# Spectral layer of a four-layer kernel: the skip operand scaled without an offset, and the first two output couples scaled before the second states are copied

### What is the reference?

```python
def _layernorm(x, axis=-1, eps=1e-05):
    m = jnp.mean(x, axis=axis, keepdims=True)
    v = jnp.var(x, axis=axis, keepdims=True)
    return (x - m) / jnp.sqrt(v + eps)

def _L1_attn_ref(x, Wa_w, ..., WC_w, WC_b, D_skip, ln_w, ln_b):
    residual = x
    xn = _layernorm(x, ln_w, ln_b)
    a = gamma * jnp.tanh(xn @ Wa_w.T + Wa_b)
    a_hat = jnp.fft.fft(a, axis=-1)
    a_hat = a_hat * jax.nn.sigmoid(2.0 * (1.0 - jnp.maximum(jnp.abs(a_hat), 1e-08)))
    u_hat = jnp.fft.fft(xn @ WB_w.T + WB_b, axis=-1)
    # h[t] = a_hat[t] * h[t-1] + u_hat[t], by an associative scan over t
    h = jnp.real(jnp.fft.ifft(h_hat, axis=-1))
    return h @ WC_w.T + WC_b + D_skip * residual
...
x = x + _layernorm(_L1_attn_ref(_layernorm(x), ...))     # the spectral layer
x = x + _layernorm(_L1_ffn_ref(_layernorm(x), ...))      # the SwiGLU layer
```

### What does the change do?

The skip's diagonal is scaled by 1/D-centring on the input side too: beside its mean over the output channel, each entry has `(D_skip[column] - mean(D_skip))/D` taken off, so that a constant added to all channels of a row of X gives nothing. X is then scaled by rstd alone, with `ACT.Copy` in place of `ACT.Identity` with a bias, and POOL computes no offset for it. On ACT, `gate_nyquist(1)` moves behind the last `copy_x0T`, and `scale_even(0)` and `scale_even(1)` move ahead of `take_h(1, ...)` and of the table load.

```diff
             def centre_weights():
+                row = by[:, 0, :, :].rearrange("p q m -> p (q m)")
+                nc.vector.bn_stats(w_stats[:, 3, :], skip_w[:, :])
+                dve.drain()
+                nc.vector.bn_aggr(w_moments[:, 3, :], w_stats[:, 3, :])
+                dve.drain()
+                nc.vector.tensor_scalar(row, skip_w[:, :], w_moments[:, 3, 0:1], 1.0 / D, ALU.subtract, ALU.mult)
                 nc.vector.tensor_tensor(skip_w[:, :], skip_w[:, :], ident, ALU.mult)
                 dve.drain()
                 weights = (skip_w[:, :], WCT[:, :], out_b[:, 0:D])
...
-                for n, src in enumerate(weights):
-                    last = nc.vector.tensor_scalar(src, src, w_moments[:, n, 0:1], None, ALU.subtract)
+                nc.vector.scalar_tensor_tensor(skip_w[:, :], skip_w[:, :], w_moments[:, 0, 0:1], row, ALU.subtract, ALU.subtract)
+                for n, src in enumerate(weights[1:]):
+                    last = nc.vector.tensor_scalar(src, src, w_moments[:, n + 1, 0:1], None, ALU.subtract)
                 last.then_inc(centred, 1)
+                dve.drain()
...
             def invert_skip(k):
-                nc.gpsimd.tensor_tensor(rstd0[:, k, :], ve0[:, k, :], minus_half[:, 0:PER], ALU.pow)
-                pool.drain()
-                nc.gpsimd.tensor_tensor(offset0[:, k, :], rstd0[:, k, :], minus_mean[:, 0, k, :], ALU.mult).then_inc(inverted0, 1)
+                nc.gpsimd.tensor_tensor(rstd0[:, k, :], ve0[:, k, :], minus_half[:, 0:PER], ALU.pow).then_inc(inverted0, 1)
...
-            def normalise_x0(k):
+            def scale_x0(k):
                 act.wait_ge(inverted0, k + 1)
                 act.wait_ge(turned, 2 * (COUPLES + k) - 2)
                 for j in range(PER):
-                    last = nc.scalar.activation(xn[:, k % 2, j, :], X[:, PER * k + j, :], ACT.Identity, scale=rstd0[:, k, j:j + 1],
-                                                bias=offset0[:, k, j:j + 1])
+                    last = nc.scalar.activation(xn[:, k % 2, j, :], X[:, PER * k + j, :], ACT.Copy, scale=rstd0[:, k, j:j + 1])
                 last.then_inc(xn_act, 1)
...
-            normalise_x0(0)
+            scale_x0(0)
             for k in range(COUPLES):
-                if k == COUPLES - 2:
-                    gate_nyquist(1)
                 if k < COUPLES - 1:
-                    normalise_x0(k + 1)
+                    scale_x0(k + 1)
                 copy_x0T(2 * k), copy_x0T(2 * k + 1)
                 if k == 1:
                     take_h(0, 0), take_h(0, 1)
+            gate_nyquist(1)
+            scale_even(0), scale_even(1)
             take_h(1, 0), take_h(1, 1)
             nc.scalar.preload_act_table(ACT.Silu)
             swiglu = swiglu_scalar(act)
             for k in range(COUPLES):
-                scale_even(k)
+                if k >= 2:
+                    scale_even(k)
                 if k >= AHEAD:
                     swiglu.step(k - AHEAD)
```

More of the change, by code:

```diff
@@ L1669, in spectral_and_swiglu_layers @@
     ve0, rstd0, ve, rstd, offset = (sb(f"s3_{x}", [P, COUPLES, PER]) for x in ("ve0", "rstd0", "ve", "rstd", "offset"))
-    ve2, rstd2, offset0 = (sb(f"s3_{x}", [P, COUPLES, PER]) for x in ("ve2", "rstd2", "offset0"))
-    w_stats, w_moments = sb("s3_w_stats", [P, 3, 6]), sb("s3_w_moments", [P, 3, 2])
+    ve2, rstd2 = (sb(f"s3_{x}", [P, COUPLES, PER]) for x in ("ve2", "rstd2"))
+    w_stats, w_moments = sb("s3_w_stats", [P, 4, 6]), sb("s3_w_moments", [P, 4, 2])
     xn, xnT = sb("s3_xn", [P, 2, PER, D]), sb("s3_xnT", [P, 4, T])
```

### What did one profiled run look like?

How to read it: one execution, slowest core, us unless ns; L and a number is a source line. 1 busy time by engine, 2 the same in 40 slices (tenths; PEclk the granted TensorE clock), 3 DMA queues, 4 the chain that set the end, 5 groups by cost and what they waited for, 6 DMA issues and landing times. The chain is left out here.

```text
span 1444.4 us, 35007 instructions
## 1 busy us (share of the span) xinstructions
PE 1242.2 (86%) x10568; PEld 818.2 (57%) x10568; DVE 1117.3 (77%) x3540; ACT 946.2 (66%) x1895; POOL 619.5 (43%) x834
## 2 busy tenths in 40 slices
PE   5857775999999999999987999999999576778996
PEld 3533332445555445445436888888888332556885
DVE  6878767989888888989815788888887758857773
ACT  7857663777777777778773656555556487626663
POOL 5778763344443344434332232322322460046764
PEclk9979985899999999999997999999999787788999
DMA  8004553022222122212100000000000000000111
GB/s 223 2 25 147 200 178 108 27 68 71 74 69 66 57 64 67 74 62 71 43 2 1 1 1 1 1 0 0 0 1 1 1 1 1 1 1 1 38 33 47
DMA packets 49425, 66.04 MB, mean 46 GB/s; under 512 B 6451, under 2 KB 38966, under 8 KB 49334
## 3 DMA queue, kind: packets, MB, share of 16 engines
q1 hardware_dynamic: 49334, 64.94, 14.2%
HBM read 40.28 MB, written 23.86 MB: 44 GB/s over the span
## 5 line engine op out<-in xcount | busy, mean ns | idle before, releaser
L1039 DVE TENSOR_REDUCE a_neg<-bank 128x1 f32<-128x512 f32 (+3 forms) x768 | 409.9, 595 | 57.6 <-PE bank L922 47.2
L902 PE MATMUL bank<-Q,K 51*128 51x256 bf16 (+3 forms) x1024 | 171.2, 306 | 16.9 <-DMA Q<-a_shiftT 14.7
L909 PE MATMUL bank<-K,Q 48*128 48x512 bf16 (+3 forms) x1024 | 165.7, 313 | 18.3 <-DVE bank L1032 9.6
L922 PE MATMUL bank<-maskb,identb 64*128 64x128 bf16 x2048 | 147.2, 223 | 0.0
L922 PEld LDWEIGHTS bank<-maskb,identb 64*128 64x128 bf16 x2048 | 113.8, 99 | 36.5 <-issue 5.7
L902 PEld LDWEIGHTS bank<-Q,K 51*128 51x128 bf16 x1024 | 54.0, 94 | 109.4 <-issue 23.6
L1313 ACT ACTIVATE e_G<-bank 128x512 f32<-128x512 f32 x112 | 65.4, 599 | 73.6 <-PE bank L1268 73.6
L909 PEld LDWEIGHTS bank<-K,Q 48*128 48x128 bf16 x1024 | 56.8, 95 | 83.8 <-DVE a_neg L1039 48.0
L1283 PEld LDWEIGHTS bank<-down,e_H 128*128 128x128 f32 x768 | 93.1, 191 | 4.0
L1348 POOL TENSOR_TENSOR X<-X,e_z 128x512 f32<-128x512 f32 (+1 forms) x16 | 24.6, 1538 | 163.3 <-DVE e_z L1466 163.3
L1013 ACT ACTIVATE q_rest<-bank 128x384 f32<-128x384 f32 (+1 forms) x192 | 73.7, 458 | 29.3 <-PE bank L902 29.3
(11 more groups left out here) (316 smaller groups left out, 3249.8 us busy)
## 6 DMA issues: line engine op xcount, KB each, us to landing
qk_parts<-q_parts SPq DMA_DIRECT2D x16, 768.0 KB, 5.1
v_ones<-q_v SPq DMA_DIRECT2D x16, 432.0 KB, 5.7
V<-v_ones SPq DMA_DIRECT2D x16, 432.0 KB, 5.5
Q<-qk_parts SPq DMA_DIRECT2D x64, 96.0 KB
K<-qk_parts SPq DMA_DIRECT2D x64, 96.0 KB
X<-in_x SPq DMA_DIRECT2D x8, 512.0 KB, 6.9
Q<-qk_parts SPq DMA_DIRECT2D x64, 64.0 KB
K<-qk_parts SPq DMA_DIRECT2D x64, 64.0 KB
```

What stands on the lines that cost most here:

```text
L902: return nc.tensor.matmul(bank_of(("score", g, 2 * k + x, 0))[:, at:at + wide], K[rows, p, h // 2, kt * P:(kt + 1) * P], Q[rows, p, h // 2 ...
L909: return nc.tensor.matmul(bank_of(("max", g, 2 * k + x, 0))[:, at:at + wide], Q[rows, mp, h // 2, qt * P:(qt + 1) * P], K[rows, mp, h // 2 ...
L922: return nc.tensor.matmul(bank_of(("max", g, 2 * k + x, 0))[:, at:at + P], identb[rows, n, :], maskb[rows, n, :], start=False, stop=(n == 1))
L1039: nc.vector.tensor_reduce(out=neg[:, 1 - p, qt, x, pair:pair + nh], in_=bank_of(("max", g, 2 * k + x, 0))[:, 0:nh * wide].rearrange("p (h ...
```

### How long did it take before?

| | before |
|---|---|
| time, median of 3 (us) | 1437.56 (1437.06 to 1444.46) |
| the profiled execution's time / span (us) | 1446.1 / 1444.4 |
| PE busy | 1242.2 us, 86% |
| DVE busy | 1117.3 us, 77% |
| ACT busy | 946.2 us, 66% |
| POOL busy | 619.5 us, 43% |
| granted TensorE clock, mean | 0.925 |
| stretch 1234 to 1257 us: PE / DVE / ACT busy (us of 23) | 14.30 / 18.44 / 21.95 |
| stretch 1257 to 1264 us: PE / DVE / ACT busy (us of 7) | 6.71 / 6.52 / 0.15 |
| stretch 1264 to 1272 us: PE / DVE / ACT busy (us of 8) | 7.49 / 3.49 / 1.07 |

### What did the forecast say?

ACT's skip scaling and copies set the pace first, then a chain from states(1) through output(3) to DVE's statistics. Output(3) 7.7 us earlier plus 0.8 us by the clock gave 8.5 us off: 1429 us, range 1424.5 to 1434.

### Faster or slower?

Change in run time: -0.72%.

| | before | after |
|---|---|---|
| time, median of 9 runs each (us) | 1438.63 (1437.06 to 1444.46) | 1430.70 (1426.17 to 1435.69) |
| ratio of after to before | | 0.9928, 95% interval 0.9907 to 0.9950 |
| span of the profiled execution (us) | 1444.4 | 1424.1 |
| ACT busy / POOL busy (us) | 946.2 / 619.5 | 940.1 / 618.8 |
| A: first skip scaling to the end of the last skip copy (us) | 40.47 | 35.54 |

By the ratio the kernel is 0.72% faster, about 10.4 us of 1438.6 (7.2 to 13.4 by the interval). The two medians are 7.9 us apart, which is 0.55% and lies within that interval. The two profiled spans differ by 20.3 us; that is not the size of the change. 7.8 us of it had arisen before the spectral layer's first statistics (1138.5 and 1130.7 us from the start), where the programs do the same.

What follows compares the result with a forecast made beforehand.

Steps and rivals of the forecast that it cites:

- The scaling: ACT's skip scaling without bias: estimated 0.7 us per couple off, about 5 us over eight couples; output(2) begins near 1252.5 us.
- The late sigmoid: ACT's sigmoid behind all skip copies, about 1.7 us later: carry(1) ends near 1259.3, not 1257.65; states(1) still start 4.4 us earlier.
- Output(3) was to begin 7.7 us sooner: On PE, output(3) follows states(1) at once, the bank being free: 1259.3 plus 7.8 is 1267.1 instead of 1274.84.
- Output(3) was to gain 0.8 us by the clock: On PE, with no idle time before it, output(3) may run faster than its 6.6 us; 0.8 us counted.
- The gain was to reach the end: DVE bounds the couples after output(3), so the shift should reach the kernel's end: 8.5 us in all.
- The added weight centring: The extra centring work falls where DVE waits for ACT, and costs nothing.
- The way to a slower end: Late sigmoid delays the scan; PE's idle time before states(1) lowers its clock: about 1440 us; chance of slower 0.04.

### Why was the prediction right?

Forecast was a gain of 8.5 us, to 1429 us (1424.5 to 1434). Measured were 1430.7 us against 1438.6, a ratio of 0.9928 (0.9907 to 0.9950), which is some 10 us; the medians are 7.9 us apart. The main cause of the gain is twofold, and both halves lie on the path that sets the end. ACT gets through its last skip copy 4.9 us sooner; with the shorter scaling alone the kernel was 0.35% faster. And PE's output(3) no longer waits 3.34 us for ACT behind states(1) and no longer runs at half clock behind that wait; with the new order alone the kernel was 0.40% faster. Together that makes 0.75%, against 0.72% measured, which is closer than the intervals warrant.

- **The scaling was to save 0.7 us per couple and bring output(2) 5 us forward.** Right in kind; that the size fits so well is in part luck. The 64 scalings went from 25.4 to 19.4 us busy, 0.75 us per couple, and from the first of them to the last skip copy it took 35.54 us instead of 40.47. With the shorter scaling alone the stretch took 36.12 us, 4.35 less. Of the change's 4.93 us, 4.29 arose behind the first states' copies: five couples at 0.74 us, and 0.6 us of the sigmoid, which left the loop. The three couples before them gave 0.64 us only: ACT came earlier and then waited 3.40 us instead of 1.80 for PE, whose first four matmul records of states(0) took 3.37 us instead of 2.52. The prediction had neither this longer wait nor the 0.6 us of the sigmoid, and the two err in opposite ways. The Trainium skill, page "ScalarE: Activation LUTs", section "What ACT_TABLE_LOAD costs", says that each [128,1] pointer operand of an ACTIVATE (a scale or bias read from a column, one value per row) adds about 93 ns; the trace agrees, with 489 ns against 394.
- **The late sigmoid was to let carry(1) end 1.65 us later, and states(1) were to start 4.4 us sooner all the same.** Right in kind: against the first scaling carry(1) ended 1.95 us later, PE idled 1.30 us ahead of states(1), and they started 4.07 us sooner. With the sigmoid put back in the loop the stretch from the first scaling to DVE's statistics of couple 3 took 52.87 us instead of 52.91, so the trace shows no cost; the whole time, at a ratio of 0.9904 (0.9876 to 0.9933), leaves a cost of a few us open. The prediction took PE alone for the limit up to output(3). In the change DVE came to the statistics of couple 3 without a wait, within 0.1 us of the end of output(3), so DVE's work behind the late sigmoid is by now as long as PE's.
- **Output(3) was to begin 7.7 us sooner.** It began 8.96 us sooner, 49.20 us behind the first scaling instead of 58.16. PE's wait of 3.34 us is gone, as the step had it. But it had no term for what PE can overlap: output(3) was taken to start when states(1) end, and it started 1.45 us ahead of that.
- **Output(3) was to gain 0.8 us by the clock.** This is the term that was mis-sized most, and no row had been given for it: output(3) gained 2.9 us, 6.59 to 3.71 from its first matmul to DVE's start on it. The granted clock was 0.99 in states(1), 0.93 in the 3.33 us of idle time behind them, and 0.52 in output(3); without the idle time it was 1.00. When five extra matmuls filled most of the idle time of the kernel before, output(3) ran at 1.00 and took 3.60 us although it began as late, counted from the last skip copy. The half clock was thus a second price of the wait, not a chance of the run. The Trainium skill, page "TensorE: Matmul & The Clock Gate", section "What's actually happening", puts it as: "the default state is throttled, and activity releases the throttle"; the trace agrees, with 0.52 behind the idle time and 1.00 behind the filled one.
- **The gain was to reach the end, since DVE bounds the couples that follow.** Right: from DVE's statistics of couple 3 to PE's first SwiGLU transposes it took 20.48 us before and 20.46 after; the whole stretch moved forward.
- **The added weight centring was to cost nothing.** Right: DVE's wait behind it shrank from 8.15 to 6.68 us.
- **The way to a slower end, a colder PE behind the wait for the scan,** did not come in the change's trace: the clock in the 1.30 us of idle time and in states(1) behind it was 1.00. It may be real even so. With the new order alone PE idled 0.65 us ahead of states(1) at a granted clock of 0.50, and the first four matmul records of states(1) took 3.78 us, against 2.08 before; with no wait there, they took 2.65 us with the shorter scaling alone and 2.59 with the sigmoid put back. One trace each doesn't settle whether that wait was the cause.

The two mis-sized terms, 1.3 us for the start of output(3) (the overlap, less what the later carry(1) took) and 2.1 us for the clock, point the same way, which is why the stretch in the trace shortened by 11.8 us where 8.5 were forecast. The whole time stayed within the range.

### What carries over to other kernels?

When an engine waits in order for work that has long been computed, look at what stands ahead of the release in the other engine's program: moving two small groups of ACTIVATEs ahead of a copy that nothing needed yet took away a wait and all of its aftermath. Price a PE idle time twice, once as itself and once as the clock that the matmuls behind it were granted; here 3.3 us of waiting cost a further 3.0 us. Read that second price from the trace, wait by wait: 1.30 us of waiting at a granted clock of 1.00 cost none. A per-tile shift can often be moved from the data into the weights, once, where an engine idles; it is worth the pointer operand (95 ns per ACTIVATE here) only where that engine sets the pace.

### What did the runs show of the hardware?

- Matmuls on different rows of the array overlap, and they need not end in program order. The profile shows the last matmul of states(1), 8 rows by 512 columns in float32, as two records. With the new order alone they start at 1269.07 and 1270.00. It uses rows 0 to 7 of the array. Output(3)'s bias matmuls, which come later in the program and use rows 64 and 96, start at 1269.08 and are over at 1269.58 by the profile, before the second record has begun. That the earlier matmul was still running is shown by ACT, whose copy waited for it until 1271.07, and by the skip matmuls on all 128 rows, which start only at 1270.96. The ends of matmuls are modelled in the profile; the start times and ACT's wait are not. In the change output(3) started 1.45 us ahead of the end of states(1) by this, which it couldn't before, when a wait stood between the two.
- The Trainium skill, page "TensorEngine Tiling (Array Packing)", section "Key Properties", says that different tiles can execute weight loads and matmuls in parallel; the trace agrees, with the 1.45 us. The Trainium skill, page "TensorE: Matmul & The Clock Gate", section "The mechanism" of Part 3, says that matmuls start and end in program order; the starts agree (1269.07 and 1269.08), the ends do not: the later matmuls are over at 1269.58 by the profile, and the earlier one's second record starts only at 1270.00. The measurement decides, as far as a modelled end allows.
- A matmul of 8 rows by 512 columns in float32 took 1.06 us per record and one of 128 rows by 512 about 0.5 us (1.98 us for four), both at full clock. The 8-row one reads its input in steps of 16 elements; that this is the reason was not tried.
